# Second token half's attention nine dense tiles earlier, and Q's weights requested among the last convolution weights

## What was changed

Units 8 to 15 start behind dense tiles 41, 44, ..., 62 instead of 50, 53, ..., 71. Each of the first three quarters of wq is asked for right behind one of the last three convolution weight pieces, the fourth behind them; the separate wait for the eighth-last piece falls away, since each of these requests already stands behind a wait for the sixth-last piece or a later one.

```diff
-G_SLOT1 = 50
+G_SLOT1 = 41
...
             e.dma_start(out=wraw[p % NSLOT][:, :], in_=cw[oc, g, :, :]
                         ).then_inc(wraw_ld[p % NSLOT], 16)
-        e.wait_ge(sem["piece_t"], NPC - 7)
-        for q in range(4):
-            wq_load(q)
+            if p >= NPC - 3:
+                wq_load(p - NPC + 3)
+        wq_load(3)
         half_load(wkb, wk, 0, "wk0_ld")
         half_load(wkb, wk, 1, "wk1_ld")
```

## The program it belongs to

```python
# x: (4, 2048, 4096); attention branch of the layer
x = conv1d(inputs, conv_w, 3 taps, SAME) + conv_b        # 4096 -> 3072
q, k, v = split(x, 3)                                    # 1024 each, blocks of 128 tokens
qh, kh, vh = q@wq + bq, k@wk + bk, v@wv + bv             # 16 heads of 64
p = softmax(mask(qh/8 @ kh^T))                           # causal inside a block
o = (p @ vh) @ wo + bo
a = o @ proj_w + proj_b                                  # 1024 -> 4096
x = layernorm(inputs + a)
x = layernorm(x + x@W^T + b + sum_e((x@A_e^T) * probs_e @ B_e))
```

## Baseline

| | |
|---|---|
| time, median of 3 | 1517.95 us (1516.84 to 1521.91) |
| the profiled execution | 1515.36 us, span of the slowest core (6) 1513.8 us |
| spans of the 8 cores | 1499.9 to 1513.8 us, granted clock 0.994 to 0.996 |
| busy: TensorE (PE) | 1460.9 us, 97% |
| busy: VectorE (DVE), ScalarE (ACT) | 759.5 us (50%), 277.3 us (18%) |
| DMA | 188.18 MB, mean 124 GB/s |
| first and last q/k matmul start | 722.6 us, 808.5 us |

### Profiler output for the unedited kernel

How to read it: one execution, slowest core, us unless ns; L and a number is a source line. 1 busy time by engine, 2 the same in 40 slices (tenths; PEclk the granted TensorE clock), 3 DMA queues, 4 the chain that set the end, 5 groups by cost and what they waited for, 6 DMA issues and landing times.

```text
span 1513.8 us, 20093 instructions; the slowest of 8 cores (1499.9 to 1513.8 us)
## 1 busy us (share of the span) xinstructions
PE 1460.9 (97%) x7200; PEld 667.8 (44%) x7200; DVE 759.5 (50%) x1289; ACT 277.3 (18%) x735; POOL 143.1 (9%) x255
## 2 busy tenths in 40 slices
PE   5899999999999999999999899999999999999996
PEld 2344444444444444444444444545444444444442
DVE  5777666666666676666153796752111211211144
ACT  2222000000000000000365574422000100100034
POOL 1011111111111111113000000010000000000000
PEclk9999999999999999999999999999999999999998
DMA  8886776777766767777977343882625526427359
GB/s 206 213 214 129 114 115 110 114 115 115 115 114 112 116 115 115 113 115 119 166 128 133 110 164 97 211 174 55 117 38 97 93 50 109 80 46 125 56 153 292
DMA packets 64784, 188.18 MB, mean 124 GB/s; under 512 B 6704, under 2 KB 6832, under 8 KB 64688
## 3 DMA queue, kind: packets, MB, share of 16 engines
q0 software_dynamic: 42416, 130.04, 52.4%
q1 hardware_dynamic: 22272, 56.86, 11.7%
HBM read 300.12 MB, written 16.78 MB: 209 GB/s over the span
## 4 chain that ended last, share of the span: by engine, by line
PE 84%; DMA 10%; DVE 2%; issue 1%; SPq 1%; ACT 1%; POOL 0%; ACTq 0%; DVEq 0%; POOLq 0%
PE psB L313 19%; PE psA L313 18%; PE psB L478 15%; PE psA L478 15%; PE psA L437 6%; DMA xs<-xT 4%; DMA wvb<-wv 3%; PE psA L406 2%; PE psA L417 2%; PE psA L427 2%; PE psB L458 2%; PE psB L284 2%; DMA wraw<-cw 2%; DMA bias_a<-projb 1%; SPq L951 1%
## 5 line engine op out<-in xcount | busy, mean ns | idle before, releaser
L478 PE MATMUL psA<-wfs,x1ta 128*128 128x512 bf16 x1024 | 228.2, 379 | 0.0
L478 PE MATMUL psB<-wfs,x1tb 128*128 128x512 bf16 x1024 | 226.2, 379 | 0.0
L677 DVE TENSOR_TENSOR w<-wraw 128x512 f32<-128x512 bf16 x176 | 121.4, 690 | 188.4 <-DMA wraw<-cw 186.5
L313 PE MATMUL psA<-xt,wraw 128*128 128x512 bf16 x704 | 213.0, 379 | 2.0 <-DVE wab L681 2.0
L313 PE MATMUL psB<-xt,wraw 128*128 128x512 bf16 x704 | 211.3, 379 | 0.0
L313 PE MATMUL psB<-xt,wab 128*128 128x512 bf16 x704 | 209.4, 379 | 0.0
L313 PE MATMUL psA<-xt,wab 128*128 128x512 bf16 x704 | 209.4, 379 | 0.0
L892 POOL DMA_DIRECT2D wraw<-cw x192 | 102.0, 531 | 607.3 <-PE psA L313 260.0
L478 PEld LDWEIGHTS psB<-wfs,x1tb 128*128 128x128 bf16 x1024 | 100.2, 98 | 120.9
L478 PEld LDWEIGHTS psA<-wfs,x1ta 128*128 128x128 bf16 x1024 | 99.6, 98 | 117.2
L680 DVE TENSOR_TENSOR wab<-w,wraw 128x512 bf16<-128x512 f32 x176 | 121.8, 692 | 19.3 <-DVE w L677 1.4
(11 more groups left out here) (105 smaller groups left out, 1091.2 us busy)
## 6 DMA issues: line engine op xcount, KB each, us to landing
wraw<-cw POOLq DMA_DIRECT2D x192, 384.0 KB, 5.7
wfs<-Wp POOLq DMA_DIRECT2D x32, 1024.0 KB, 8.9
xs<-xT SPq DMA_DIRECT2D x32, 513.0 KB, 19.2
xst<-xn SPq DMA_DIRECT2D x16, 1024.0 KB, 5.8
out<-stg SPq DMA_DIRECT2D x32, 512.0 KB, 6.7
pjw<-projw POOLq DMA_DIRECT2D x8, 1024.0 KB, 50.5
wqb<-wq POOLq DMA_DIRECT2D x4, 512.0 KB, 13.5
wkb<-wk POOLq DMA_DIRECT2D x2, 1024.0 KB, 28.0
```

Of the source, the lines that this page charges most:

```text
L313: mm = e.matmul(pbank((oc % 2) * 4 + comp), w, xt_ap(dc, comp), start=(dc == 0), stop=(dc == DC - 1))
L478: mm = e.matmul(pbank(half * 4 + t), x1t_tile(half, dc, t), wfs[n % NWS][:, i * 512:(i + 1) * 512], start=(dc == 0), stop=False)
L677: e.tensor_add(w02[:, :], raw[:, 0:n], raw[:, 2 * n:3 * n]).then_inc(sem["w02_v"], 1)
```

## Expected

PE was taken to bound the kernel, so the change could only move its few idles. The terms -2.9 + 0.5 - 1 + 2 gave -1.4 us, with small issue gaps about -2 us: 1516 us, range 1510.5 to 1520.5.

## Measured

About level: a run takes 0.25% more time than it did.

The changed kernel took 1522.0 us, median of 22 runs, beside 1517.14 us for the kernel before in as many runs. The ratio is 1.0025, 95% interval 1.0017 to 1.0034, or +3.8 us: slower, by a little.

A forecast was written before the change was run, and what follows sets the result against it.

The forecast's parts named there:

- I expect their slack to cover most of it and take off 0.5 us: Convolution's end: the last weight pieces share the queue with wq; slack covers most of it, leaving a 0.5 us cost.
- The waits for wk and wv gone, -2.9 us.: Q's weights: PE's waits of 2.2 us for wv and 0.7 us for wk both vanish, -2.9 us.
- The large exponential wait in the projection of half 0 stays.: At tile 56 the 4.4 us exponential wait stays, since unit 13 stands there as unit 10 did.
- A wait ahead of wo, about 3 us instead of 1.3.: At wo of half 0, unit 9's exponentials precede unit 7's evacuation on ScalarE; PE waits longer, costing near 2 us.
- 1 us given back in the projection of half 0, as small waits on VectorE.: In half 0's projection the later small VectorE waits, 0.6 us and a few tenths more, go: 1 us.
- Somewhat more from small issue gaps: Extra gain from small issue gaps, no place given, taking the sum from -1.4 to about -2 us.
- The strongest way to slower: Last convolution weights land late behind wq while ScalarE falls behind in the wo tiles, adding some 7 us: 1523 us.

## Review

### Why the prediction was wrong

The prediction was 1516.0 us, 2 us faster, range 1510.5 to 1520.5; it came out 3.8 us slower by the ratio, with a median of 1522.0 us.

**"I expect their slack to cover most of it and take off 0.5 us": this is the step that failed.** It stood for what the last convolution weights lose when wq shares their queue. The loss was 4.7 us on the late cores, the four that ask for their last convolution weights after 705 us and that set the time (from 13.1 to 17.8 us between that request and the first q matmul). On core 6 the last weights were used 11.8 us after their request instead of 7.4 us. With wq alone moved that stretch was 16.9 us, with attention alone moved 13.1 us, and with only one quarter of wq ahead 14.5 us: the delay goes with the loads standing ahead. The slack was there to be read in the trace before: on its slowest core at most 0.2 us between VectorE's last combination of weights and the start of the last piece, and 0.3 to 1.1 us on the other late cores. I had the wait ended by wv in hand, but never asked how late the loads that would be overtaken already were.

**The waits for wk and wv gone, -2.9 us.** Right, and a little small: 3.4 us on the late cores, where the stretch from the first q to the last k matmul went from 84.6 to 81.2 us. On the slowest core it was 4.7 us, since behind the wait for wv the granted clock had been 0.50 there and now was not; the sum priced only the waits. Together with the loss, this half of the change came to +1.3 us instead of -2.4 us, and to +0.4 us with wq alone moved. On the cores that are early nothing was won, since they had no such wait.

**The large exponential wait in the projection of half 0 stays.** Right: it was 3.4 to 4.0 us on the cores before and 3.1 to 5.1 us after. The 4.4 us that I gave it are two waits, the larger 4.0 us.

**A wait ahead of wo, about 3 us instead of 1.3.** Right in mechanism and size: 3.1 to 3.3 us instead of 1.4 us, because ScalarE has unit 9's exponentials ahead of unit 7's evacuation. Putting only these exponentials behind the evacuation brought the wait back to 1.4 us and took the move of attention from a ratio of 1.0014 (1.0003 to 1.0024) to 0.9992 (0.9979 to 1.0005). What the term lacked was the clock: behind the longer wait some cores ran their first wo matmuls at a granted clock of 0.50, 16 of them in 6.44 us instead of 3.61. In the profile after it hit cores 2 and 5, which did not set the end; in the profile of attention moved alone it hit the slowest core.

**1 us given back in the projection of half 0, as small waits on VectorE.** The size is near and the reason is wrong, so this is luck. The wait of 0.6 us that I took off lies in the projection of half 1, where it did not go but stood at 4.1 us on the same core. In the projection of half 0 and the wo tiles behind it the late cores' stretch did fall by 5.9 us. The work that left it is three sets of scores (0.43 + 0.33 us each in the chain), of transposes (0.45) and of products with v (0.35), 4.7 us, so 1.2 us came back there. But the two stretches that took the work in grew by 7.1 us, 0.7 more than that work and the longer wait, so about 0.5 us is left. Which gaps it comes from is not shown.

**"Somewhat more from small issue gaps".** Nothing showed it; it had no row behind it.

**The strongest way to slower** named late convolution weights together with ScalarE falling behind in the wo tiles. The first came true. The second did not at its size: the stretch of wo of half 0 grew by 3.1 us, of which 2.7 are the work that moved in.

Main cause: moving Q's loads ahead cost 4.7 us at the end of the convolution where it bought 3.4, and attention's new place cost 1.2 us net (122.2 instead of 121.0 us from k to the last wo), through the order on ScalarE. The second is what was forecast, +1 us; the first is where the forecast was lost. Alone, the first measured 1.0010 (0.9995 to 1.0024), an interval that includes no cost at all, and the second 1.0014 (1.0003 to 1.0024); together 1.0025 (1.0017 to 1.0034).

These stretches add to 2.5 us. The other 2.5 us by which the late cores' spans differ between the two profiles lie in the projection of half 1, 68.1 instead of 65.6 us. Two of the four late cores make it up: there a bias load took 15.8 and 16.0 us (12.6 us on the slowest core before, 14.8 at most), PE waited 3.9 and 4.0 us, and the granted clock was 0.50 behind the wait; no late core of the kernel before waited over 2.8 us or left the full clock there. But the same wait with the half clock stands in runs that have only one half of the change or less: 69.1 us on a core with attention unmoved and one quarter of wq ahead, 68.4 with wq alone moved, 69.3 with attention alone moved. One profile of each does not tell whether the change makes it more frequent; it stays open.

### What to carry to other kernels

Before asking for a load earlier, measure the slack of the loads that it will overtake in the same queue, on the cores that finish last: here it was 0.2 us on the slowest core, and 3.4 us behind it were exchanged for 4.7 us ahead. Try it with one small piece ahead before three. When a unit of work is moved across a place where another engine's result is awaited, read the order on that engine: eight exponentials ahead of one short evacuation were the cost of the move, and with the two exchanged no cost was measured. When a row stands for a wait that the change is to remove, find out at what time it lies: a total over 270 us can belong to another stage.

### What the runs showed of the hardware

A wait of 3.1 us on PE was followed by half clock on some cores and not on others of the same program. In the run with attention alone moved five cores showed it and three did not (22.6 us in wo), and with the wait back at 1.4 us none did. So the same lengthening of a wait has two prices here, 1.7 us or up to 4.7 us. The length of the wait alone does not decide: in the kernel before, 2.2 us of waiting for wv were followed by a granted clock of 0.50 on core 6, and 2.6 to 2.9 us on cores 1, 3 and 5 were not.

In one queue, 384 KB asked for behind two loads of 512 KB took 11.8 us from request to use instead of 7.4, and 8.8 us behind one (each on core 6 or 7; over the late cores the means are 11.7, 7.0 and 8.8). The Trainium skill, "DMA: Bandwidth & Descriptors", section "Queues, rings and completion order", describes each queue as a row of rings, one ring with its own tail pointer on every DMA engine. That would fit requests being held up by those ahead, but that section gives the order within a ring only for the queues of SyncE and ScalarE, and the loads here are GpSimd's; no run here had the same loads in two queues.

Of each pair of cores (0 and 1, 2 and 3, 4 and 5, 6 and 7) one asked for its last convolution weights at 705.5 us or later and the other at 703.7 us or earlier, in each of the six profiles. Which of the two it is changes from run to run, and why is not shown.
